# The depthwise phase of a convolution-attention kernel: PSUM banks split by image columns, and one load per matrix tile

## The chip, the cores and the metric

The kernel runs on one core of a Trainium2 chip. A core has TensorE (matrix products into the PSUM memory), VectorE and ScalarE (arithmetic between PSUM and the on-chip memory SBUF), GpSimd (here copies, and the issue of some transfers) and SyncE, SP for short, which issues the other transfers. Sixteen DMA engines move the data. Each engine runs its own list of instructions and meets the others through semaphores.

The metric is the device time of one execution in microseconds. Three executions of the kernel before took 13,769.41, 13,789.94 and 13,803.88 us; the median is 13,789.94 us.

## The reference

The input is 32 images of 192 channels of 64 x 64 pixels. Two layers follow each other, each with a residual.

```python
x = x + L0(groupnorm(x))     # window attention with depthwise convolutions
x = x + L1(groupnorm(x))     # a long 55 x 55 convolution with made filters

# L0, cut to what matters here
q, k = split(conv1x1(x, w_qk))
v = conv1x1(x, w_v)
cape = depthwise5x5(v, w_cape) + b_cape
q = windows(depthwise5x5(q, w_q5) + b_q5 + cape)
k = windows(depthwise5x5(k, w_k5) + b_k5 + cape)
out = softmax(q * SCALE @ k.T) @ windows(v)
return unwindow(out) + cape
```

The change is in the three depthwise 5 x 5 convolutions: of v (giving `cape`), of q and of k, each over all 192 channels.

## The kernel before

The program runs six phases one after the other, with a barrier of all engines between two of them: `filter_phase` makes the filters of layer 1, `project_phase` (its tiles are called `a_...`) the 1 x 1 convolutions, `depthwise_phase` (`b_...`) the 5 x 5 ones, `attention_phase` (`c_...`), `stats1_phase` (`d_...`), and `long_phase` (`e_...`) the long convolution. Tensors between phases lie in device memory.

The depthwise phase. A picture's 64 columns are taken as 32 pairs. The 128 partitions of a tile are 2 (column of the pair) x 64 (rows of the picture), and the free dimension of a `raw` tile is 32 images x 2 halves x 8 channels x 16 column pairs, 4 MB for eight channels. A half holds 16 of the 32 pairs. In that layout a 5 x 5 depthwise convolution of one channel is three 128 x 128 matrices, one for each shift d = 0, -1, 1 of the column pairs. Each matrix is cut out of a small table `w5` in device memory that a transfer lays out in SBUF as a 128 x 384 tile `t5`: row u x 64 + h of the tile is the same table read from an offset u + 6 h, so neighbouring rows overlap.

One step is one channel of one of the three tensors: 24 groups x 3 tensors x 8 channels = 576 steps. In a step:

- GpSimd keeps a ring of eight tiles `t5` filled (line 619); it refills a slot when VectorE has used it (line 625).
- ScalarE copies the tile into the layout of the three matrices in a rounded form, `th` (line 639), and the channel's 1024 columns into `xh`, 32 images x 34, whose first and last column are zero (line 640).
- VectorE subtracts to have the remainders, `tl` (line 651) and `xl` (line 654), and later, in `take`, adds the bias to the finished PSUM values and writes them over the channel's place in `raw` (line 671; line 673 adds `cape` as well).
- TensorE makes, for each shift and for each of two PSUM banks of 512 values, three products: `th` with `xh`, `th` with `xl`, `tl` with `xh` (the helper `matmul3`, lines 77 to 79). That is 3 x 2 x 3 = 18 matmuls of 512 columns.

The 1024 columns of a channel are divided over the two banks by images: bank h has images 16 h to 16 h + 15 with all their 32 column pairs (line 700). The moving operand of a matmul, read from `xh` or `xl`, is thus 16 pieces of 32 neighbouring elements, 34 apart. There are three slots of `th`, `tl`, `xh`, `xl` and PSUM, so ScalarE and VectorE can work ahead of TensorE and behind it. SP loads and stores the `raw` tiles (lines 567 to 594): v in two alternating tiles, q and k in one each. At the start it waits for the ring's last tile before it loads q and k.

The order of the work is written out by hand in each engine's list; no scheduler changes it.

Of the kernel before, what the change touches and what calls it, by code (L numbers as in the profile page):

```python
# [23 lines left out]
IMAGES, CHANNELS, HEIGHT, WIDTH = 32, 192, 64, 64  # L24
PW = 2
WP = WIDTH // PW
WH = WP // 2
HALVES = 2 * IMAGES
C8 = 8
# [28 lines left out]
FAR5, U5, LEN5 = toeplitz(K5, PAD5)  # L58
# [10 lines left out]
def view(ap, offset, dims):  # L69

    return bass.AP(tensor=ap.tensor, offset=ap.offset + offset, ap=[ap.ap[0], *dims])
# [435 lines left out]
def depthwise_phase(nc, a, qkv, qkc):  # L507
# [4 lines left out]
    STEPS = 3 * C8  # L512
    SLOTS = 3
    RING = 8
    with ExitStack() as ctx:
# [3 lines left out]
        raw = {n: sb(f"b_raw_{n}", [P, TILE]) for n in ("v0", "v1", "q", "k")}  # L519
        t5 = [sb(f"b_t{i}", [P, HEIGHT * U5]) for i in range(RING)]  # L520
# [3 lines left out]
        xh = [sb(f"b_xh{i}", [P, IMAGES, WP + 2], F32R) for i in range(SLOTS)]  # L524
# [32 lines left out]
        @block.sync  # L557
        def _(sp):
            sp.dma_start(bias[:, :], a["bias5"].partition_broadcast(P)).then_inc(b_landed, 16)
            scratch_in = {"v0": qkv[2], "v1": qkv[2], "q": qkv[0], "k": qkv[1]}  # L560
            scratch_out = {"v0": qkc[2], "v1": qkc[2], "q": qkc[0], "k": qkc[1]}

            def rows(t, g):
                return t[bass.ds(g, 1), :, :, :, :].rearrange("o p b h n -> (o p) (b h n)")

            def load(n, g):
                sp.dma_start(raw[n][:, :], rows(scratch_in[n], g)).then_inc(landed[n], 16)

            def store(n, g, k):

                sp.wait_ge(done, g * (2 * STEPS) + (2 * C8 * (k + 1) + 2 * SLOTS))
                sp.sem_inc(passed, 1)
                sp.dma_start(rows(scratch_out[n], g), raw[n][:, :]).then_inc(stored[n], 16)

            def group(g, i, m, last):

                v = f"v{i}"
                store(v, g, 0)
                store("q", g, 1)
                if not (last and i == 1):  # L580
                    sp.wait_ge(stored["q"], m * 32 + (16 * i + 16))
                    sp.sem_inc(passed, 1)
                    load("q", g + 1)
                store("k", g, 2)
                if not last:
                    sp.wait_ge(stored[v], m * 16 + 16)
                    sp.sem_inc(passed, 1)
                    load(v, g + 2)
                if not (last and i == 1):
                    sp.wait_ge(stored["k"], m * 32 + (16 * i + 16))  # L590
                    sp.sem_inc(passed, 1)
                    load("k", g + 1)

            load("v0", 0)
            sp.wait_ge(t_landed[RING - 1], 32)
            load("q", 0)
            load("k", 0)
            load("v1", 1)
            with sp.Fori(0, CG // 2 - 1) as m:
                group(m * 2, 0, m, False)  # L600
                group(m * 2 + 1, 1, m, False)
            group(CG - 2, 0, CG // 2 - 1, True)
            group(CG - 1, 1, CG // 2 - 1, True)
            for n in raw:
                sp.wait_ge(stored[n], 16 * CG if n in "qk" else 8 * CG)

        @block.gpsimd
        def _(pool):
            for t in xh + xl:
                for w in (0, WP + 1):  # L610
                    pool.memset(t[:, :, w:w + 1].bitcast(F32), 0.0).then_inc(cleared, 1)

            def load(n, r):

                row = a["w5"][bass.ds(n, 1), :]

                for u in range(PW):
                    src = bass.AP(tensor=row.tensor, offset=row.offset + u, ap=[[U5, HEIGHT], [1, HEIGHT * U5]])
                    pool.dma_start(t5[r][u * HEIGHT:(u + 1) * HEIGHT, :], src).then_inc(t_landed[r], 16)  # L619

            for r in range(RING):
                load(r, r)
            with pool.Fori(1, CG * STEPS // RING) as m:
                for r in range(RING):
                    pool.wait_ge(lo, m * (2 * RING) + (2 * r + 1 - 2 * RING))
                    pool.sem_inc(passed, 1)
                    load(m * RING + r, r)

        @block.scalar
        def _(act):  # L630
            with act.Fori(0, CG // 2) as gg:
                for j in range(2 * STEPS):
                    (tile, c), p, r = place(j), j % SLOTS, j % RING
                    if c == 0:
                        each = 16 if tile[0] == "v" else 32
                        act.wait_ge(landed[tile], gg * each + (16 if tile[0] == "v" else 16 * (j // STEPS + 1)))
                    act.wait_ge(prod, gg * (2 * STEPS) + (j + 1))
                    act.wait_ge(t_landed[r], gg * (32 * 2 * STEPS // RING) + 32 * (j // RING + 1))
                    act.activation(matrices(th[p][:, :]), toeplitz_rows(t5[r]), ACT.Copy).then_inc(hi, 1)  # L639
                    act.activation(own(xh[p]), channel(tile, c), ACT.Copy).then_inc(hi, 1)  # L640

        @block.vector
        def _(dve):
            dve.sem_inc(done, 2 * SLOTS)
            dve.wait_ge(b_landed, 16)

            def lower(gg, j):
                (tile, c), p, r = place(j), j % SLOTS, j % RING
                n = gg * (4 * STEPS) + 2 * j
                dve.wait_ge(hi, n + 1)  # L650
                dve.tensor_tensor(matrices(tl[p][:, :]), toeplitz_rows(t5[r]), matrices(th[p][:, :].bitcast(F32)),  # L651
                                  ALU.subtract).then_inc(lo, 1)
                dve.wait_ge(hi, n + 2)
                dve.tensor_tensor(own(xl[p]), channel(tile, c), own(xh[p]).bitcast(F32),  # L654
                                  ALU.subtract).then_inc(lo, 1)
                dve.wait_ge(lo, n + 2)

            def take(gg, j):

                (tile, c), p = place(j), j % SLOTS  # L660
                dve.wait_ge(prod, gg * (2 * STEPS) + (j + SLOTS + 1))
                own = bias[:, bass.ds(gg * (2 * STEPS) + j, 1)]
                if tile[0] != "v":

                    dve.wait_ge(done, gg * (4 * STEPS) + (2 * (j // STEPS * STEPS + c + 1) + 2 * SLOTS))
                for h in range(2):

                    at = lambda t: view(raw[t][:, :], h * IMAGES * C8 * WH + c * WH, [[C8 * WH, IMAGES], [1, WH]])
                    src = ps[:, p, h, :].rearrange("p (b w) -> p b w", w=WH)
                    if tile[0] == "v":  # L670
                        dve.tensor_scalar(at(tile), src, own, None, ALU.add).then_inc(done, 1)
                    else:
                        dve.scalar_tensor_tensor(at(tile), src, own, at(f"v{j // STEPS}"), ALU.add, ALU.add).then_inc(done, 1)

            def groups(gg, first):
                for j in range(2 * STEPS):
                    lower(gg, j)
                    if j:
                        take(gg, j - 1)
                    elif not first:  # L680
                        take(gg - 1, 2 * STEPS - 1)

            groups(0, True)
            with dve.Fori(1, CG // 2) as gg:
                groups(gg, False)
            take(CG // 2 - 1, 2 * STEPS - 1)

        @block.tensor
        def _(pe):
            pe.sem_inc(prod, SLOTS)  # L690
            pe.wait_ge(cleared, 4 * SLOTS)
            with pe.Fori(0, CG * STEPS // SLOTS) as m:
                n = m * SLOTS
                for p in range(SLOTS):
                    pe.wait_ge(lo, n * 2 + 2 * (p + 1))
                    pe.wait_ge(done, n * 2 + 2 * (p + 1))
                    for d in (0, -1, 1):
                        wt = slice((2 * d + 2 * FAR5) * HEIGHT, (2 * d + 2 * FAR5 + 2) * HEIGHT)
                        for h in range(2):
                            some, cols = slice(h * IMAGES // 2, (h + 1) * IMAGES // 2), slice(1 - d, 1 + WP - d)  # L700
                            last = matmul3(pe, ps[:, p, h, :], th[p][:, wt], tl[p][:, wt],
                                           xh[p][:, some, cols], xl[p][:, some, cols], start=d == 0, stop=d == 1)
                    last.then_inc(prod, 1)


# [831 lines left out]
```

## Time and profile before

| | |
|---|---|
| median of three executions | 13,789.94 us |
| the profiled execution, time / span | 13,803.88 us / 13,802.2 us |
| TensorE busy | 13,104.9 us, 95% |
| VectorE busy | 10,916.9 us, 79% |
| ScalarE busy | 8,455.5 us, 61% |
| GpSimd busy | 4,974.9 us, 36% |
| depthwise phase, first matmul to last store of VectorE | 2033.65 to 4570.75 us |

A busy share is the time in which at least one instruction of the engine is at work. Matmuls overlap one another, so the duration of one matmul is longer than the distance between two starts; the rows of a timeline give the starts. "PEclk" is the clock that TensorE was granted, as a share of 2.4 GHz. The idle time before a group of instructions is given with what ended it.

### The profile page before, as it was taken

The page shows a single profiled execution, that of the slowest core. Times are in us where ns is not written, and L with a number is a line of the kernel's source. Part 1 is how long each engine was busy: PE and PEld are TensorE (multiplying, and loading weights), DVE is VectorE, ACT ScalarE, POOL GpSimd, SP SyncE. Part 2 cuts the span into 40 slices and gives each one's busy share as a digit, 9 for nine tenths or more (in the row PEclk, how much of TensorE's full clock was granted, in tenths as well). Part 3 has the DMA queues.
Part 4 walks back from the last instruction along what each step waited for, and adds up shares of the span by engine and source line. Part 5 has one row for each costly group of instructions (what it writes and reads, how often), then busy time and mean ns, then how long its engine had stood idle before and what let it go on. Part 6 is the DMA issues. An engine that isn't in the chain of part 4 may idle for free. (4 is left out here: it accounts for less than half of the span.)

```text
span 13802.2 us, 232280 instructions
## 1 busy us (share of the span) xinstructions
PE 13104.9 (95%) x75776; PEld 11040.4 (80%) x75776; DVE 10916.9 (79%) x14129; ACT 8455.5 (61%) x11182; POOL 4974.9 (36%) x4380
## 2 busy tenths in 40 slices
PE   5888879999999899999999999969999999999999
PEld 5877877777777677777777777759999999999999
DVE  4333437777777688888888888879999999999999
ACT  4777764444444577777777777735555555555555
POOL 1111112222222466666666666623333333333332
PEclk9999989999999999999999999979999999999999
DMA  6999997778777555555555555444444444444443
GB/s 146 217 214 215 216 239 280 283 281 291 272 288 282 150 141 140 142 140 141 139 142 140 141 139 142 119 113 127 127 126 116 128 127 126 127 116 128 126 126 90
DMA packets 1946691, 2327.38 MB, mean 169 GB/s; under 512 B 44546, under 2 KB 1840834, under 8 KB 1887554
## 3 DMA queue, kind: packets, MB, share of 16 engines
q1 hardware_dynamic: 1860354, 1839.83, 46.8%
q0 software_dynamic: 86016, 484.84, 15.8%
q14 instruction: 310, 2.53, 0.1%
q8 instruction: 11, 0.18, 0.0%
HBM read 1507.09 MB, written 817.40 MB: 168 GB/s over the span
## 5 line engine op out<-in xcount | busy, mean ns | idle before, releaser
L77 PE MATMUL e_ps<-e_xh,e_th 128*128 128x480 f32 (+7 forms) x8640 | 2950.6, 342 | 69.0 <-DVE e_xl L1420 69.0
L79 PE MATMUL e_ps<-e_xh,e_tl 128*128 128x480 f32 (+7 forms) x8640 | 2959.3, 343 | 0.0
L78 PE MATMUL e_ps<-e_xl,e_th 128*128 128x480 f32 (+7 forms) x8640 | 2951.7, 342 | 0.0
L1067 DVE TENSOR_REDUCE c_nmax<-c_ps_s 128x2 f32<-128x512 f32 x2048 | 1406.9, 687 | 766.8 <-PE c_ps_s L922 713.0
L1027 ACT ACTIVATE c_prob<-c_ps_s,c_nmax 128x256 f32<-128x256 f32 x4096 | 1714.3, 471 | 409.9 <-DVE c_nmax L1067 382.2
L1358 POOL TENSOR_TENSOR e_g<-e_t 128x3777 f32<-128x3777 f32 x192 | 1246.0, 6490 | 1432.5 <-DVE e_xl L1420 1403.1
L77 PEld LDWEIGHTS e_ps<-e_xh,e_th 128*128 128x128 f32 x8640 | 1623.1, 188 | 153.9 <-DVE e_xl L1420 70.6
L78 PEld LDWEIGHTS e_ps<-e_xl,e_th 128*128 128x128 f32 x8640 | 1625.8, 188 | 86.3
L79 PEld LDWEIGHTS e_ps<-e_xh,e_tl 128*128 128x128 f32 x8640 | 1624.7, 188 | 79.5
L1390 ACT ACTIVATE e_th<-e_g 128x1920 fp32r<-128x1920 f32 x384 | 1581.7, 4119 | 5.3 <-PE e_ps L79 2.5
L1417 DVE TENSOR_TENSOR e_tl<-e_g,e_th 128x1920 fp32r<-128x1920 f32 x384 | 1523.0, 3966 | 6.3 <-ACT e_th L1390 3.2
L77 PE MATMUL b_ps<-b_xh,b_th 128*128 128x512 f32 x3456 | 1408.3, 408 | 54.0 <-DVE b_xl L654 54.0
L639 ACT ACTIVATE b_th<-b_t 128x384 fp32r<-128x384 f32 x576 | 529.3, 919 | 1488.5 <-PE b_ps L79 1448.7
L436 ACT ACTIVATE a_tok<-a_ps 128x576 f32<-128x576 f32 x1024 | 1155.0, 1196 | 448.7 <-DMA k<-a_tok 287.3
L78 PE MATMUL b_ps<-b_xl,b_th 128*128 128x512 f32 x3456 | 1404.4, 406 | 0.0
L79 PE MATMUL b_ps<-b_xh,b_tl 128*128 128x512 f32 x3456 | 1403.1, 406 | 0.0
L619 POOL DMA_DIRECT2D b_t<-in_w x1152 | 595.1, 517 | 1921.0 <-DVE b_tl L651 1810.4
L930 PEld LDWEIGHTS c_ps_p<-c_ident,c_prob 128*128 128x128 f32 x8192 | 1018.0, 140 | 280.6 <-issue 0.6
L930 PE MATMUL c_ps_p<-c_ident,c_prob 128*128 128x128 f32 x8192 | 1226.0, 272 | 0.0
L1390 ACT ACTIVATE e_th<-e_t 128x1920 fp32r<-128x1920 f32 x192 | 782.8, 4077 | 717.1 <-PE e_ps L79 665.1
L863 POOL TENSOR_TENSOR c_x1t<-c_attn,c_rcx 128x384 f32<-128x384 f32 x512 | 624.3, 1219 | 1433.7 <-DVE c_attn L1094 1428.3
L946 PE MATMUL c_ps_w<-c_probT,c_v 128*64 128x256 f32 x8192 | 1110.9, 392 | 0.6 <-issue 0.3
(150 smaller groups left out, 27515.6 us busy)
## 6 DMA issues: line engine op xcount, KB each, us to landing
e_t<-kpad POOLq DMA_DIRECT2D x384, 944.8 KB, 10.5
b_t<-in_w POOLq DMA_DIRECT2D x1152, 96.0 KB, 8.3
q<-a_tok SPq DMA_DIRECT2D x64, 1536.0 KB, 20.4
k<-a_tok SPq DMA_DIRECT2D x128, 768.0 KB, 13.7
v<-a_tok SPq DMA_DIRECT2D x64, 1536.0 KB, 17.6
b_raw_v<-v SPq DMA_DIRECT2D x24, 4096.0 KB, 25.1
b_raw_q<-q SPq DMA_DIRECT2D x24, 4096.0 KB, 14.8
b_raw_k<-k SPq DMA_DIRECT2D x24, 4096.0 KB, 24.8
```

Of the source, the lines that this page charges most:

```text
L77: pe.matmul(out, w_hi, x_hi, start=start, stop=False)
L78: pe.matmul(out, w_hi, x_lo, start=False, stop=False)
L79: return pe.matmul(out, w_lo, x_hi, start=False, stop=stop)
L436: act.activation(dst, ps[:, slot(k), :, 0:NC], ACT.Copy).then_inc(prod_free, 1)
L863: pool.tensor_tensor(pair(x1t[h][:, :], w % HW), attn[w % 2][:, :].rearrange("p (b h d) -> p b h d", b=2, h=HEADS), pair(rcx[h][:, 0, :], ...
L930: m = pe.transpose(ps_p[:, u % 2, e * TOKENS + kb * P:e * TOKENS + (kb + 1) * P], prob[:, u, e, kb * P:(kb + 1) * P], ident[:, :])
L946: m = pe.matmul(ps_w[HP * e:HP * (e + 1), 0:TOKENS], vs[p][:, kb, 2 * two + e, :], probT[two][:, e, kb, :, :].rearrange("p b t -> p (b t)" ...
L1027: act.activation(prob[:, h, b, :], ps_s[:, h % 2, b * TOKENS:(b + 1) * TOKENS], ACT.Exp, bias=nmax[:, h, b:b + 1]).then_inc(expd, 1)
L1067: dve.tensor_reduce(nmax[:, h, :], ps_s[:, h % 2, :].rearrange("p (b t) -> p b t", b=2), AX.X, ALU.max, negate=True).then_inc(maxed, 1)
L1358: pool.tensor_tensor(g[:, :], t[p][:, 0:TL55 - PW], t[p][:, PW:TL55], ALU.subtract).then_inc(g_made, 1)
L1390: act.activation(taps(th[s][:, :]), matrices(p, s), ACT.Copy).then_inc(hi, 1)
L1417: dve.tensor_tensor(taps(tl[s][:, :]), matrices(j % 2, s), taps(th[s][:, :].bitcast(F32)), ALU.subtract).then_inc(lo, 1)
```

## The change

Two things are edited in `depthwise_phase`, and nothing elsewhere. First, the two PSUM banks are divided by columns: bank h now has all 32 images with the half h of their column pairs, 16 each. `take` writes each bank to the places that answer to it. Second, a tile `t5` is loaded by one transfer of 128 rows, whose source has the offset u as a dimension of its own, in place of two transfers of 64 rows; the semaphores that count landings are counted in sixteens, where they were in thirty-twos.

```diff
@@ sync engine
             load("v0", 0)
-            sp.wait_ge(t_landed[RING - 1], 32)
+            sp.wait_ge(t_landed[RING - 1], 16)
             load("q", 0)
@@ GpSimd, load(n, r)
-                for u in range(PW):
-                    src = bass.AP(tensor=row.tensor, offset=row.offset + u, ap=[[U5, HEIGHT], [1, HEIGHT * U5]])
-                    pool.dma_start(t5[r][u * HEIGHT:(u + 1) * HEIGHT, :], src).then_inc(t_landed[r], 16)
+                src = bass.AP(tensor=row.tensor, offset=row.offset, ap=[[1, PW], [U5, HEIGHT], [1, HEIGHT * U5]])
+                pool.dma_start(t5[r][:, :], src).then_inc(t_landed[r], 16)
@@ scalar engine
-                    act.wait_ge(t_landed[r], gg * (32 * 2 * STEPS // RING) + 32 * (j // RING + 1))
+                    act.wait_ge(t_landed[r], gg * (16 * 2 * STEPS // RING) + 16 * (j // RING + 1))
@@ vector engine, take(gg, j)
-                    at = lambda t: view(raw[t][:, :], h * IMAGES * C8 * WH + c * WH, [[C8 * WH, IMAGES], [1, WH]])
+                    at = lambda t: view(raw[t][:, :], (h * C8 + c) * WH, [[2 * C8 * WH, IMAGES], [1, WH]])
@@ tensor engine
                         for h in range(2):
-                            some, cols = slice(h * IMAGES // 2, (h + 1) * IMAGES // 2), slice(1 - d, 1 + WP - d)
+                            cols = slice(1 + h * WH - d, 1 + (h + 1) * WH - d)
                             last = matmul3(pe, ps[:, p, h, :], th[p][:, wt], tl[p][:, wt],
-                                           xh[p][:, some, cols], xl[p][:, some, cols], start=d == 0, stop=d == 1)
+                                           xh[p][:, :, cols], xl[p][:, :, cols], start=d == 0, stop=d == 1)
```

On TensorE, ScalarE, VectorE and SP the same instructions stand in the same order as before; only what their operands point at differs. On GpSimd the list differs. Its list of before, at the start of the depthwise phase and in the first turn of its loop (`b_xh` and `b_xl` are the tiles whose margins are cleared, `b_t` is a tile of the ring; an ISA row ahead of a transfer is a wait or a count):

```order
L611 MEMSET b_xh 128x32 x6
L611 MEMSET b_xl 128x32 x6
L619 DMA b_t<-in_w 64x384 x16
L623 UNCONDITIONAL_BRANCH
L623 ISA
L619 ISA
L619 DMA b_t<-in_w 64x384
L619 ISA
L619 DMA b_t<-in_w 64x384
L625 REGISTER_ALU
```

The same place in the changed kernel:

```order
L611 MEMSET b_xh 128x32 x6
L611 MEMSET b_xl 128x32 x6
L617 DMA b_t<-in_w 128x1x384 x8
L621 UNCONDITIONAL_BRANCH
L621 ISA
L617 ISA
L617 DMA b_t<-in_w 128x1x384
L623 REGISTER_ALU
```

Sixteen transfers ahead of the loop became eight, and the two of each slot in the loop became one.

## Rows read from the trace of the kernel before

**Rows 1.** The page: busy time of each engine over the span.

```profile
PE 13104.9 (95%) x75776; PEld 11040.4 (80%) x75776; DVE 10916.9 (79%) x14129; ACT 8455.5 (61%) x11182; POOL 4974.9 (36%) x4380
```

**Rows 2.** Busy time by windows, in the depthwise phase.

```profile
core 0: us, PE busy (x) PEld busy (x) DVE busy (x) ACT busy (x) POOL busy (x), PEclk, DMA share, GB/s
2034.00:4560.00 2526.00, 2516.14 (x10331) 1963.10 (x10331) 1906.32 (x2294) 1075.34 (x1149) 586.20 (x1135) 1.00 0.78 280
```

**Rows 3.** Waits in the depthwise phase: total us, times, longest us.

```profile
POOL b_t L619 <- DVE b_tl L651: 1810.4, 549, 11.2
ACT b_th L639 <- PE b_ps L79: 1448.7, 573, 4.5
DVE b_raw_v L671 <- PE b_ps L79: 207.3, 192, 4.8
PE b_ps L77 <- DVE b_xl L654: 54.0, 11, 44.1
```

**Rows 4.** Timeline of TensorE in one step: start us, duration us, instruction.

```profile
3000.90 0.42 PE L77 MATMUL b_ps<-b_xh,b_th 128*128 128x512 f32 x1
...
3002.37 0.40 PE L77 MATMUL b_ps<-b_xh,b_th 128*128 128x512 f32 x1
...
3003.82 0.40 PE L77 MATMUL b_ps<-b_xh,b_th 128*128 128x512 f32 x1
...
3005.27 0.42 PE L77 MATMUL b_ps<-b_xh,b_th 128*128 128x512 f32 x1
```

**Rows 5.** Groups of instructions in the depthwise phase: busy us, mean ns, idle before.

```profile
L77 PE MATMUL b_ps<-b_xh,b_th 128*128 128x512 f32 x3456 | 1408.3, 408 | 54.0 <-DVE b_xl L654 54.0
...
L619 POOL DMA_DIRECT2D b_t<-in_w x1152 | 595.1, 517 | 1921.0 <-DVE b_tl L651 1810.4 <-issue 71.5
...
L651 DVE TENSOR_TENSOR b_tl<-b_t,b_th 128x384 fp32r<-128x384 f32 x576 | 497.8, 864 | 92.2 <-ACT b_th L639 74.5 <-issue 17.7
L671 DVE TENSOR_SCALAR b_raw_v<-b_ps,b_bias 128x512 f32<-128x512 f32 x384 | 270.7, 747 | 207.3 <-PE b_ps L79 207.3
...
L654 DVE TENSOR_TENSOR b_xl<-b_raw_k,b_xh 128x1024 fp32r<-128x1024 f32 x192 | 234.3, 1220 | 0.0
```

**Rows 6.** Timeline of TensorE in the attention and the long phase.

```profile
6000.29 0.40 PE L921 MATMUL c_ps_s<-c_kz_hi,c_q_lo 128*128 128x512 f32 x1
6000.53 0.39 PE L922 MATMUL c_ps_s<-c_kz_lo,c_q_hi 128*128 128x512 f32 x1
6000.76 0.60 PE L930 MATMUL c_ps_p<-c_ident,c_prob 128*128 128x128 f32 x4
...
12000.10 0.29 PE L77 MATMUL e_ps<-e_xh,e_th 128*128 128x288 f32 x1
...
12000.50 0.39 PE L77 MATMUL e_ps<-e_xh,e_th 128*128 128x512 f32 x1
...
12001.19 0.37 PE L77 MATMUL e_ps<-e_xh,e_th 128*128 128x480 f32 x1
```

**Rows 7.** Busy time by windows, in the attention and the long phase.

```profile
5000.00:6000.00 1000.00, 991.22 (x6543) 719.25 (x6541) 819.23 (x1756) 757.37 (x1753) 605.23 (x584) 1.00 0.54 138
...
11000.00:12000.00 1000.00, 1000.00 (x5571) 946.88 (x5570) 978.06 (x620) 571.91 (x248) 309.51 (x123) 1.00 0.48 123
```

**Rows 8.** The matrix tiles `b_t`: time from issue to landing.

```profile
DMA to landing us min/median/max: 2.5/8.3/24.9
```

**Rows 9.** Timeline at the start of the depthwise phase, all engines.

```profile
2013.60 8.33 POOL L619 DMA_DIRECT2D b_t<-in_w  x16
2030.52 0.86 ACT L639 ACTIVATE b_th<-b_t 128x384 fp32r<-128x384 f32 x1 [39.82 <-DMA b_raw_v<-v]
...
2034.12 0.33 SPq L567 DMA_DIRECT2D b_raw_q<-q  x1
```

## The prediction

> **What bounds the kernel now.** I read the page first: TensorE is busy 95% of the span, VectorE 79% [rows 1]. An average over six phases decides nothing, so I took the phase that the diff touches, the depthwise one, from the first to nearly the last of its matmuls. There TensorE is busy 2516 of 2526 us at a granted clock of 1.00, its 2.4 GHz level, VectorE 1906, ScalarE 1075, GpSimd 586, and the DMA engines 0.78 [rows 2]. The waits of that phase say the same: ScalarE and GpSimd wait for matmuls or for VectorE's subtraction, and TensorE waits 54 us in all, 44.1 of them its very first wait [rows 3]. So between 2034 and 4569 us TensorE never starves, and the phase's length is the number of matmuls times the distance between two starts. The reader should not take the 406 ns that the groups give as a matmul's price: the matmuls overlap. The price is the distance of the starts. One channel step is 18 matmuls; its first starts at 3000.90 and the next step's first at 3005.27, so 4.37 us or 242.8 ns each [rows 4]. Its three shifts take 1.47, 1.45 and 1.45 us [rows 4]. The count is 3 x 3456 = 10,368 [rows 5].
>
> **The change part by part.** *The matmuls' moving operand.* Their number, their 512 columns, their weights and their order stay as they are. What changes is how the 512 columns lie in the tile: 16 runs of 32 neighbouring elements before, 32 runs of 16 after, with gaps between the runs in both. No row of before shows runs of 16, so I bound the price from the nearest rows. Matmuls of 512 columns whose moving operand is one unbroken run exist in two other phases: the long convolution spaces three of them over 12000.50 to 12001.19, 230 ns each, and the attention's two over 6000.29 to 6000.76, 235 ns each [rows 6]. All stand at clock 1.00 [rows 2, 7]. So the broken operand costs 242.8 - 235 = 7.8 to 242.8 - 230 = 12.8 ns more per matmul, with 16 runs; the middle is 10.3 ns, or 0.64 ns for each run. Is that excess paid per run, or once for an operand in pieces? Two readings speak for per run. First, the part of a matmul that does not grow with its columns is small: 288 unbroken columns take (12000.50 - 12000.10) / 3 = 133 ns [rows 6], so from 288 to 512 the distance grows by 0.444 ns a column, and 133 - 288 x 0.444 leaves 5 ns as fixed. Second, the excess depends a little on where the runs begin: the shift-0 block is 0.02 us longer than the other two [rows 4], although part of that is the step's first matmul. Taking it per run, 32 runs cost another 10.3 ns: 253.1 ns a matmul, 4.56 us a step, and 10,368 x 10.3 ns = +107 us. The ends are 10,368 x 7.8 = +81 and 10,368 x 12.8 = +133 us. From below, the operand in pieces could cost the same however many pieces there are, which is 0; I see no reason for a gain, as no run becomes longer. From above, all of 242.8 - 512 / 2.4 = 29.5 ns could belong to the 16 runs, which gives +306 us, but the unbroken rows lie 17 to 22 ns over 213 too [rows 6], so that end is far. I take +107, the row-based middle.
>
> None of it is hidden: TensorE is the engine that everything waits for in this phase [rows 3]. What is late next is nothing. VectorE's step is 864 + 1220 + 2 x 747 = 3.58 us [rows 5], under both 4.37 and 4.56.
>
> *The matrix loads.* GpSimd now issues one transfer of 128 rows for a tile instead of two of 64. Before, 1152 issues cost 595 us of GpSimd [rows 5], 517 ns each; GpSimd waits 1810 us for VectorE in the same phase [rows 3], so a saving of up to half is worth 0 here. One issue of 128 rows is not in the trace; its bounds are 0.52 us (as one of 64) and 1.03 us (as two), and at either GpSimd has some 3 us per step to spare. The landing: a reload is issued when a slot's matrix has been split and is needed eight steps, 8 x 4.37 = 35 us, later; the landings of before are 8.3 us in the median and 24.9 at most [rows 8]. The bytes are the same, so I cost this at 0; the cover ends if a landing passes about 30 us.
>
> *The start of the phase.* The issues end at 2013.60 + 8.33 = 2021.93 us, and ScalarE's first work waits for the first 4 MB tile until 2030.52 [rows 9]. If half of the 8.33 us goes, that tile still decides: 0. The waits that are recounted from 32 to 16 go with it: SP's first q load leaves at 2034.12 and has until step 8, some 35 us later [rows 9].
>
> *VectorE's store.* Each `take` still moves 512 elements in runs of 16, now 1024 bytes apart and not 512. Its price lies between 747 ns, as before, and the 1220 ns of a subtraction of twice its size [rows 5]. The step has 4.37 - 3.58 = 0.79 us of cover, 0.39 us for each of two. At 747 ns it costs 0; at 1220 ns the step would be VectorE's 4.52 us and 576 x 0.15 = +86 us longer, though not beside the forecast's 4.56 us, which covers it. I take 747 ns, the row of the same instruction, so 0.
>
> **The sum.** The profiled execution took 13,803.88 us for a span of 13,802.2; +107 makes 13,911. That execution is the slowest of the three runs shown, 14 us over their median of 13,789.94, so the median of after should be 13,790 + 107 = 13,897; I say 13,900.
>
> **The rivals.**
> - *One price for an operand in pieces, whatever their number.* Not slower. In its favour: both kernels use the same two-level pattern, and the d = -1 and d = +1 blocks cost the same 1.45 us though their runs begin at different places [rows 4]. Against: the small fixed part, 5 ns, of the unbroken rows. Its place is the distance between matmul starts; it gives 242.8 ns again and +0, 13,790 us. It decides as long as the distance stays under 247 ns, because 4 ns x 10,368 is 41 us, 0.3% of the run, about what a measurement of this kernel can tell from no change. The Trainium skill's page "TensorE: Matmul & The Clock Gate" (Back-to-back issue gap) has a warm gap that follows from the number of columns alone, N / 2.4 plus 2.5 ns; by that rule this rival holds. The trace disagrees with its figure, 216 ns for 512, since 230 to 243 ns stand in the rows.
> - *Only an element alone at the edge of a piece costs.* In the shift-0 block the runs begin one element off, so each run has one end of a single element; with twice as many runs there are twice as many ends. The price is at most the 0.02 us that this block is longer, once more per step: 576 x 0.02 = +12 us, 13,802 us, no measurable change. Against it: blocks at shift -1 and +1, whose pieces end in twos and fours, are also 7 to 12 ns over the unbroken rows. The Trainium skill's page "SBUF — State Buffer" (Door 1, its note on 16-byte lines) says that a line needs two hits for full bandwidth and that a move to a new line costs; by that rule shift 0 alone gets dearer, which is this rival. Rows 4 show the right sign and too small a size.
> - *Everything over 213 ns is the runs'.* +306 us, 14,096 us. Against it stand the unbroken rows.
> - *The loads or the stores become the bound*: a 128-row transfer landing after 30 us, or a `take` over 747 + 390 = 1137 ns. ScalarE would then wait for a landing, or TensorE for `done`. Each 0.1 us over the cover costs 58 us over 576 steps. Nothing in the rows points there.
> - *Faster.* It would need 4 ns less per matmul, or 41 us elsewhere; the start has at most 8 us and is covered.
>
> **How the numbers follow.** Per run: 0.56, with its own range of +81 to +155 (the ends above, with room for pieces that cost more when short), 13,870 to 13,945. One price: 0.25. Edges alone: 0.08. All the excess: 0.05. Loads or stores: 0.02. Faster: 0.04. Slower by over 0.3% is 0.56 + 0.05 + 0.02 = 0.63; within is 0.25 + 0.08 = 0.33; faster is 0.04. The range must take in the two cases without change, so it goes from 13,775, a little under the median, to 13,950; left out are the 0.05 above, most of the 0.04 and 0.02, and some spread.
>
> **What would show it.** Right: starts in the depthwise phase about 253 ns apart, a step of 4.56 us, TensorE still waiting for nothing, and the other phases as long as before. The first rival: 243 ns and a phase of the same length. The edge rival: shift 0 alone longer. Wrong in the cover: a wait of ScalarE for `b_t`, or of TensorE for VectorE inside the phase. The two lines of GpSimd should show 576 issues and a longer wait for VectorE, and no time gained from it.

## The result and the profile after

The changed kernel takes 14,184.82 us, the median of four executions (14,161.61 to 14,193.97), where the kernel before takes 13,791.73 us in the same comparison. The ratio is 1.0285, with a 95% interval of 1.0266 to 1.0303: 393 us slower, more than three times the 107 us that were forecast and outside the range. The profiled execution of the changed kernel took 14,058.98 us, less than that median. Its projection phase, which the change does not touch, ended 154 us sooner than in the profiled execution of before: the first load of a matrix tile is issued at 1859.33 us, where [rows 9] have 2013.60. The other four executions have no trace, so it is not shown that this is the whole reason. The two profiles are therefore compared inside the depthwise phase.

That phase by windows, from the first matmul to nearly the last (the columns are those of [rows 2]):

```profile
1878.00:4826.00 2948.00, 2804.86 (x10357) 2032.46 (x10358) 1908.38 (x2302) 1062.68 (x1152) 447.35 (x568) 0.97 0.70 241
```

VectorE and ScalarE do what they did and GpSimd issues less, in 422 us more. TensorE has become dearer and idler: its busy time went from 2516 to 2805 us, what is left beside it from 10 to 143 us, and the granted clock from 1.00 to 0.97. The waits of the phase from 2000 us on, so without its first 120 us (waiting engine and line, whom it waited for, us in total, times, longest us), to be read beside [rows 3]:

```profile
POOL b_t L617 <- DVE b_tl L649: 2071.3, 475, 11.0
ACT b_th L637 <- PE b_ps L79: 1413.3, 470, 8.0
ACT b_th L637 <- DMA b_t<-in_w: 391.4, 36, 15.2
DVE b_tl L649 <- ACT b_th L637: 160.9, 29, 7.0
PE b_ps L77 <- DVE b_xl L652: 140.6, 38, 6.0
```

The third line is new. ScalarE waits for matrix tiles, 36 times in this stretch and 38 times (429.8 us, 32.2 of them its very first wait) in the whole phase, and it passes the wait on: VectorE waits for ScalarE, TensorE for VectorE. The tiles' time from issue to landing, which was 2.5/8.3/24.9 us in [rows 8], now reads:

```profile
DMA to landing us min/median/max: 6.2/12.0/47.6
```

And the timeline of TensorE between two stalls, as [rows 4] (start us, duration us): one step, from its first matmul to the next step's.

```profile
3000.72 0.43 PE L77 MATMUL b_ps<-b_xh,b_th 128*128 128x512 f32 x1
3000.99 0.43 PE L78 MATMUL b_ps<-b_xl,b_th 128*128 128x512 f32 x1
...
3005.49 0.43 PE L77 MATMUL b_ps<-b_xh,b_th 128*128 128x512 f32 x1
```

Eighteen matmuls take 4.77 us, 265 ns each, where [rows 4] had 242.8. That is 22 ns x 10,368 = +228 us. From the first matmul to the end of VectorE's last store the phase went from 2537 to 2950 us, +413, so some 185 us are not the matmuls' distance. They come from the stalls. TensorE's waits after its first one went from 10 us (54.0 less 44.1 in [rows 3]) to the 140.6 us above, which is 131 us more. Some 54 us are left. They fit the lower clock: behind a stall the starts are 0.43 us apart and not 0.265, as here, where the granted clock is 0.50.

```profile
2045.91 0.63 PE L79 MATMUL b_ps<-b_xh,b_tl 128*128 128x512 f32 x1
2046.34 0.63 PE L77 MATMUL b_ps<-b_xh,b_th 128*128 128x512 f32 x1
```

The mean clock gives only an upper end for this: 0.03 of 2948 us is 88 us, but it counts time in which TensorE was idle, and a matmul at half the clock takes 0.43 us, less than twice 0.265.

Where a stall lies is seen in the second group. ScalarE's line of time, and the windows around it:

```profile
2026.21 1.05 ACT L638 ACTIVATE b_xh<-b_raw_q 128x1024 fp32r<-128x1024 f32 x1
2041.77 0.86 ACT L637 ACTIVATE b_th<-b_t 128x384 fp32r<-128x384 f32 x1 [14.51 <-DMA b_t<-in_w]
2042.53 1.04 ACT L638 ACTIVATE b_xh<-b_raw_q 128x1024 fp32r<-128x1024 f32 x1
2051.56 0.86 ACT L637 ACTIVATE b_th<-b_t 128x384 fp32r<-128x384 f32 x1 [7.98 <-DMA b_t<-in_w]
```

```profile
2012.00:2036.00 24.00, 24.00 (x93) 17.39 (x92) 16.70 (x21) 6.43 (x7) 3.94 (x5) 1.00 1.03 347
2036.00:2060.00 24.00, 15.21 (x47) 10.83 (x46) 9.18 (x11) 7.07 (x8) 2.36 (x3) 0.79 0.75 230
```

In the first window the DMA engines are full (share 1.03): SP has issued the 4 MB tile of v at 1999.02 and that of k at 2012.08, and the matrix tiles wait among them. In the second TensorE runs dry and comes back with a mean clock of 0.79, that is partly at its lower level of 1.2 GHz. The timeline of ScalarE shows the same at 2168 and 2290 us, once a group.

### The profile page after: what moved, and what is told of

Its sections match the earlier page's. It is cut to its first block and busy times, and to the rows that moved or that the text cites. A ratio compares the mean times of both kernels' runs of the same rounds, so it can differ in the third digit from the quotient of the medians.

```text
span 14057.3 us, 230568 instructions
## 1 busy us (share of the span) xinstructions
PE 13382.5 (95%) x75776; PEld 11097.1 (79%) x75776; DVE 10912.7 (78%) x14129; ACT 8450.3 (60%) x11182; POOL 4846.6 (34%) x3804
## 5 line engine op out<-in xcount | busy, mean ns | idle before, releaser
L77 PE MATMUL b_ps<-b_xh,b_th 128*128 128x512 f32 x3456 | 1510.8, 437 | 177.1 <-DVE b_xl L652 177.1
L79 PE MATMUL b_ps<-b_xh,b_tl 128*128 128x512 f32 x3456 | 1509.7, 437 | 0.0
L78 PE MATMUL b_ps<-b_xl,b_th 128*128 128x512 f32 x3456 | 1507.4, 436 | 0.0
L617 POOL DMA_DIRECT2D b_t<-in_w x576 | 453.9, 789 | 2472.4 <-DVE b_tl L649 2168.6
```

The lines of the kernel that those rows point to most:

```text
L77: pe.matmul(out, w_hi, x_hi, start=start, stop=False)
L78: pe.matmul(out, w_hi, x_lo, start=False, stop=False)
L79: return pe.matmul(out, w_lo, x_hi, start=False, stop=stop)
```

## The experiments

They ran beside the kernel before on three chips on which that takes 13,635 to 13,638 us and its projection phase is as short as in the profile just shown. On one of them the changed kernel was run once more:

> The changed kernel itself, beside the kernel before on the chip of the other experiments, where the projection phase ahead of the changed one is some 150 us shorter. Theory: the change does not touch that phase, so the difference is again about 390 us: 14,030 us. With the split alone at +210 and the one load alone at +336, the two together are less than their sum, 546, as longer steps give the loads more time. Rival: the difference depends on the chip and is another one here, by more than 60 us.

Measured: 14,032.92 us, ratio 1.0288 (1.0273 to 1.0304), +396 us, 40 waits of ScalarE for tiles (431.6 us, beside the 38 and 429.8 above). The difference is the same there.

**One half of the change at a time.** The split alone takes the changed kernel and gives it the two loads back, and with them the counts of the semaphores:

```diff
-                src = bass.AP(tensor=row.tensor, offset=row.offset, ap=[[1, PW], [U5, HEIGHT], [1, HEIGHT * U5]])
-                pool.dma_start(t5[r][:, :], src).then_inc(t_landed[r], 16)
+                for u in range(PW):
+                    src = bass.AP(tensor=row.tensor, offset=row.offset + u, ap=[[U5, HEIGHT], [1, HEIGHT * U5]])
+                    pool.dma_start(t5[r][u * HEIGHT:(u + 1) * HEIGHT, :], src).then_inc(t_landed[r], 16)
```

> The banks are split by columns as in the changed kernel, but each matrix tile is loaded by two transfers as before. Theory: two separate costs add up, the matmuls' distance (265 ns in the changed kernel, 243 before) and late matrix loads; this kernel has the first alone: 265 ns a matmul, +22 x 10,368 = about +230 us, 14,020 us, and ScalarE never waits for b_t. Rival: the loads come late because of the split (other places of VectorE's stores, other times of the big transfers): then this kernel is as slow as the changed one, 14,185 us, with the same waits for b_t.

Measured: 13,848.43 us, ratio 1.0156 (1.0139 to 1.0173), +210 us. ScalarE never waits for a matrix tile, a step takes 4.77 us as in the changed kernel, and the phase's clock is 1.00. The rival falls: the split does not delay the loads.

The load alone is the opposite edit, the kernel before with the one transfer of three levels:

> The banks are split by images as before, but each matrix tile is loaded by one transfer of 128 rows. Theory: the one transfer is cut into about 400 packets instead of 128 and lands late while the 4 MB tiles of v and k are loaded; matmuls 243 ns apart as before, ScalarE waits for b_t once or twice in each of the 24 groups, and because eight steps are only 35 us here (38 in the changed kernel) the loss is at least the changed kernel's 190 us: +190 to +250 us, 13,980 to 14,040 us. Rival: the loads alone cost nothing, 13,790 us.

Measured: 13,974.64 us, ratio 1.0252 (1.0235 to 1.0269), +336 us, more than expected. Its matmuls are 243 ns apart as before. Its waits, in the form of [rows 3]:

```profile
ACT b_th L637 <- PE b_ps L79: 1261.1, 480, 8.1
ACT b_th L637 <- DMA b_t<-in_w: 561.6, 46, 32.9
DVE b_tl L649 <- ACT b_th L637: 373.9, 45, 67.6
PE b_ps L77 <- DVE b_xl L652: 296.5, 54, 37.2
```

Here TensorE loses more than in the changed kernel, 296.5 against 177.1 us in the whole phase (of each, some 37 are the start), and the clock over the phase is 0.95. The tiles land as late, 47.6 us at most, but eight steps are 35 us and not 38. So the costs of the two halves, 210 and 336, are not additive: together they cost 396. That the slower matmuls of the split give the late loads more time fits ScalarE's waits for tiles, 561.6 us here and 431.6 in the changed kernel, but was not tested by itself.

**Is it the landing?** The changed kernel with twice the slots:

```diff
-    RING = 8
+    RING = 16
```

> The changed kernel with 16 slots in the ring of matrix tiles instead of 8. Theory: a landing of up to 48 us fits into 16 steps of 4.76 us (76 us), so the waits for b_t go and the time is that of the split alone, about 14,020 us. Rival: the engines that carry the transfers are full for longer than that or the loss is elsewhere (a lower clock, VectorE): the time stays near 14,185 us.

Measured: 13,868.51 us, ratio 1.017 (1.0153 to 1.0187). The landings are as late as before, and nothing waits for them but the start:

```profile
DMA to landing us min/median/max: 6.3/15.1/47.2
```

```profile
ACT b_th L637 <- PE b_ps L79: 1697.8, 573, 6.6
ACT b_th L637 <- DMA b_t<-in_w: 32.6, 1, 32.6
```

This is 20 us above the split alone (13,848.43), where the changed kernel is 184 us above it. So nearly all that the one load costs beside the split is this wait; where the 20 us come from was not found.

**Why do they land late?** In a stretch of 2300 us, from 2000 to 4300 us (for before 2200 to 4500), the queue of GpSimd's transfers moved this many packets, in the kernel before, the changed kernel and the one that follows here (kind, packets, MB, share of 16 engines):

```profile
q0 software_dynamic: 50169, 102.85, 17.9%
```

```profile
q0 software_dynamic: 163764, 89.13, 18.8%
```

```profile
q0 software_dynamic: 33489, 102.93, 16.5%
```

By the tiles moved in each stretch (the MB over 0.1966 MB) these are 96, some 360 and 64 packets a tile. Most of those that the changed kernel adds are small: over all queues 145,972 packets are under 512 bytes, where the kernel before has 18,798. The third kernel asks whether the many packets and the late landing are due to one transfer of 128 rows or to its source of three levels. It is the one-load kernel with another source:

```diff
-                src = bass.AP(tensor=row.tensor, offset=row.offset, ap=[[1, PW], [U5, HEIGHT], [1, HEIGHT * U5]])
+                src = bass.AP(tensor=row.tensor, offset=row.offset, ap=[[2, P], [1, HEIGHT * U5]])
```

> The kernel before with one transfer of 128 rows for a tile whose source has two levels in place of three (128 rows, 2 elements apart, so the matrices hold other values and the convolution is not computed); bytes, rows and issues are those of the one-load kernel. Theory: the third level of the source makes the transfer 368 packets in place of 96, most under 512 bytes, and these land late; with two levels there are about 96 again, landings stay under 30 us and ScalarE does not wait for b_t: time as before, 13,640 us. Rival: one transfer of 128 rows lands late whatever its source: 13,975 us and the same waits.

Measured: 13,642.56 us in one execution, beside 13,634.63 us, no wait of ScalarE for tiles, and

```profile
DMA to landing us min/median/max: 3.2/7.6/16.5
```

One transfer of 128 rows need not land late: here the latest takes 16.5 us. The many packets and the late landing go with the source of three levels. (The distance of the source rows, 2 elements and not 6, was changed with it and not tested by itself.)

Why three levels are slow can be seen where nothing but a matrix tile moves. The first row is the changed kernel, the second the third kernel; the last two numbers are the busy share of the 16 DMA engines and the GB/s:

```profile
2185.20:2186.80 1.60, 1.60 (x8) 1.15 (x7) 0.71 (x1) 0.00 (x0) 0.79 (x1) 1.00 0.13 52
1943.80:1945.00 1.20, 1.20 (x6) 0.95 (x5) 0.92 (x2) 0.98 (x2) 0.00 (x0) 1.00 0.61 136
```

0.13 of 16 is two engines at work at a time, 0.61 is ten. So the tile of three levels moves through some two engines. That the slowest level of its source has two items fits this, and was not varied. Its quickest landing takes 6.2 us where that of two levels takes 3.2, and at 52 GB/s its 0.1966 MB are an estimated 3.8 us of data even alone; beside the 4 MB tiles, with the DMA engines full, those two have other work as well. That fits landings of 47.6 us. So do the added packets, and no run separates the two.

**What does a matmul's distance follow?** Four kernels, which do not compute the convolution, measured six forms of the moving operand each; a form is read by three matmuls of every step, and a step's first matmul is known from ScalarE, which goes on when the last one of the step before has ended. First:

```diff
-                            some, cols = slice(h * IMAGES // 2, (h + 1) * IMAGES // 2), slice(1 - d, 1 + WP - d)
+                            first, stride, runs, length = FORMS[d, h]
+                            cut = lambda t: view(t[p][:, :, :], first, [[stride, runs], [1, length]])
                             last = matmul3(pe, ps[:, p, h, :], th[p][:, wt], tl[p][:, wt],
-                                           xh[p][:, some, cols], xl[p][:, some, cols], start=d == 0, stop=d == 1)
+                                           cut(xh), cut(xl), start=d == 0, stop=d == 1)
```

> The kernel before, whose matmuls read the moving tile in six different forms, one for each shift and bank (they read other elements, so the convolution is not computed): one run of 512 from element 0; one run of 512 from element 1; 16 runs of 32, 34 apart, as before; 16 runs of 32, 48 apart, each run beginning at a multiple of 64 bytes; 32 runs of 16, 34 apart, as in the changed kernel; 32 runs of 16, 32 apart, each at a multiple of 64 bytes. Theory of pieces (each new run costs, the shorter the run the more): 232, 232, 243, 243, 265, 265 ns. Rival, theory of edges (a run costs by the 64-byte lines that it touches beyond its own length): 232, 232, 243, 232, 265, 232 ns. Rival, equal price for each run: 232, 232, 243, 243, 253, 253.

The timeline of TensorE (every third matmul; the six forms begin at 3002.27 in the order of the text, and the next step at 3006.61):

```profile
3002.27 0.40 PE L77 MATMUL b_ps<-b_xh,b_th 128*128 128x512 f32 x1
...
3002.97 0.39 PE L77 MATMUL b_ps<-b_xh,b_th 128*128 128x512 f32 x1
...
3003.66 0.41 PE L77 MATMUL b_ps<-b_xh,b_th 128*128 128x512 f32 x1
...
3004.39 0.40 PE L77 MATMUL b_ps<-b_xh,b_th 128*128 128x512 f32 x1
...
3005.10 0.42 PE L77 MATMUL b_ps<-b_xh,b_th 128*128 128x512 f32 x1
...
3005.89 0.41 PE L77 MATMUL b_ps<-b_xh,b_th 128*128 128x512 f32 x1
...
3006.61 0.40 PE L77 MATMUL b_ps<-b_xh,b_th 128*128 128x512 f32 x1
```

The differences over three are 233, 230, 243, 237, 263 and 240 ns. The fifth and the sixth form have the same 32 runs of 16 and differ in where these lie: 263 against 240. The fifth is the form of the changed kernel, and stands near its 265 in a kernel that is otherwise the one before. So my theory of pieces falls, and so does the equal price for each run. The edges theory was nearest; f2 and f3 asked how wide its line is.

> The kernel before with six other forms of the moving operand (it reads other elements, so the convolution is not computed): 8 runs of 64, 68 apart; 16 runs of 32, 33 apart; 32 runs of 16, 32 apart, all beginning in the middle of a 64-byte line; the same, all beginning one element past a line's start; 64 runs of 8, 16 apart, each inside one line; 64 runs of 8, 17 apart, half of them over a line's end. Theory of lines, from the first six forms (a run of 16 that stays in its line took 240, one that does not 265): 236, 243, 265, 265, about 250, over 280 ns. Rival, pieces of under some size cost, wherever they lie: the two forms of 16 both near 240 and the two forms of 8 equal.

Measured, in the order of the text: 233, 233, 243, 280, 236 and 280 ns. Runs that begin in the middle of a 64-byte line cost 243 and not 265, so a line is not 64 bytes.

> The kernel before with six more forms (the convolution is not computed): 16 runs of 32, 48 apart, beginning 1, 4, 8 and 15 elements past the start of a 64-byte line; 32 runs of 16, 32 apart, beginning 4 and 15 elements past. Theory of lines: each of the four has three lines a run and takes 243 or a little more, the two others 265, alike for every offset. Rival, it is the 16-byte or 32-byte step that counts: offsets 4 and 8 take the 237 and 240 of the aligned forms, and only 1 and 15 cost.

Measured: 253, 237, 233, 255, 239 and 279 ns. The rival holds: beginning 4 or 8 elements on is free, 1 or 15 is not. Four elements are 16 bytes. Counting the 16-byte lines that the 512 elements touch, the forms fall on a line of 1.5 ns each, which f4 tested on forms not yet seen:

> The kernel before with six forms that were not measured yet (the convolution is not computed), to test a count: a matmul's distance follows the number of 16-byte lines (four elements) that its 512 elements touch, two neighbouring pieces that share a line counting it once. From the forms so far: 128 lines 230 to 240 ns, 132 lines 233, 136 lines 243, 144 lines 253 to 257, 160 lines 280, so 231 + 1.5 ns for each line over 128. Runs of 32: 36 apart, 128 lines, 232 to 237; 35 apart, 140 lines, 249. Runs of 16: 17 apart, 136 lines, 243; 18 apart, 144 lines, 255; 20 apart, 128 lines, 232 to 240; 33 apart, 152 lines, 267. Rival, pieces: the four forms with 32 runs of 16 are alike, 263 to 280, and the two with 16 runs of 32 alike, 243. Rival, 64-byte lines: 20 and 17 apart cost as much as 18 apart.

```profile
2999.51 0.40 PE L77 MATMUL b_ps<-b_xh,b_th 128*128 128x512 f32 x1
...
3000.21 0.41 PE L77 MATMUL b_ps<-b_xh,b_th 128*128 128x512 f32 x1
...
3000.96 0.41 PE L77 MATMUL b_ps<-b_xh,b_th 128*128 128x512 f32 x1
...
3001.68 0.42 PE L77 MATMUL b_ps<-b_xh,b_th 128*128 128x512 f32 x1
...
3002.45 0.41 PE L77 MATMUL b_ps<-b_xh,b_th 128*128 128x512 f32 x1
...
3003.17 0.43 PE L77 MATMUL b_ps<-b_xh,b_th 128*128 128x512 f32 x1
...
3003.96 0.40 PE L77 MATMUL b_ps<-b_xh,b_th 128*128 128x512 f32 x1
```

| form (runs x length, distance) | lines | 231 + 1.5 per line over 128 | measured, ns |
|---|---|---|---|
| 16 x 32, 36 | 128 | 231 | 234 |
| 16 x 32, 35 | 140 | 249 | 248 |
| 32 x 16, 17 | 136 | 243 | 242 |
| 32 x 16, 18 | 144 | 255 | 257 |
| 32 x 16, 20 | 128 | 231 | 241 |
| 32 x 16, 33 | 152 | 267 | 261 |
| kernel before: 16 x 32, 34 | 136 | 243 | 243 |
| changed kernel: 32 x 16, 34; shifts 0 / -1, 1 | 160 / 144 | 263 in the mean | 265 |

(The measured numbers are means over some 40 steps of the timeline, and the rows shown are one step.) Both rivals fall: 32 runs of 16 stand between 241 and 261 ns by their distance alone, and 17 and 20 apart are cheaper than 18. The count is a good guide and not exact: the four forms whose runs of 16 all begin on a line (128 lines) take 239 to 243 ns where 231 are counted, and 64 runs of 8, 17 apart, touch 176 lines and take 280 in place of 303. The fifth form of f1 touches 144 lines, for which 255 ns are counted, and takes 263. Nor do the two kinds of shift of the changed kernel, 160 and 144 lines, stand apart by the 24 ns that the count gives; the three shifts take 266, 265 and 264 ns. Only their mean fits, so for these forms something beside the count is at work that the runs leave open.

**Two kernels from that.** The first puts the images 48 elements apart, so that shift 0 begins on a line:

```diff
-        xh = [sb(f"b_xh{i}", [P, IMAGES, WP + 2], F32R) for i in range(SLOTS)]
+        xh = [sb(f"b_xh{i}", [P, IMAGES + 1, ROW], F32R) for i in range(SLOTS)]    # ROW, LEFT = 48, 16
...
-                            some, cols = slice(h * IMAGES // 2, (h + 1) * IMAGES // 2), slice(1 - d, 1 + WP - d)
+                            cut = lambda t: view(t[p][:, :, :], h * IMAGES // 2 * ROW + LEFT - d, [[ROW, IMAGES // 2], [1, WP]])
```

> The kernel before with the images of xh and xl 48 elements apart in place of 34, the columns from element 16 on, so that the runs of shift 0 begin at a multiple of 64 bytes and those of the other shifts one element beside it. Theory of lines: shift 0 goes from 244 to 237 ns and the others stay at 243: 576 x 6 x 7 = 24 us less, 0.2%. Rival, every run beside a line's start costs more when it is beside it by one element: the others get slower and the time is the same or up to 30 us more. Rival, no effect of the place: no change.

Measured: 13,690.95 us, ratio 1.0042 (1.0028 to 1.0055), slower by 56 us. Shift 0 is 236 ns, the others 254 and 256: 128 lines, and 144 twice. The first rival holds, as the count of 16-byte lines would have it, but its loss is above the 30 us that it was given.

The second lets two neighbouring images share one zero column:

```diff
-        xh = [sb(f"b_xh{i}", [P, IMAGES, WP + 2], F32R) for i in range(SLOTS)]
+        xh = [sb(f"b_xh{i}", [P, IMAGES * ROW + 1], F32R) for i in range(SLOTS)]    # ROW = WP + 1
...
-                            some, cols = slice(h * IMAGES // 2, (h + 1) * IMAGES // 2), slice(1 - d, 1 + WP - d)
+                            cut = lambda t: view(t[p][:, :], h * IMAGES // 2 * ROW + 1 - d, [[ROW, IMAGES // 2], [1, WP]])
```

> The kernel before with the images of xh and xl 33 elements apart in place of 34: one zero column stands between two images and serves both. The two banks are divided by images as before. Theory of lines: 132 in place of 136 lines for every shift, 233 to 237 ns in place of 243, 6 to 10 ns less in each of 10,368 matmuls, 60 to 100 us less: about 13,550 us where the kernel before takes 13,635, 0.6% faster. VectorE's 3.58 us a step still fit under 18 x 233 ns = 4.20 us. Rival: VectorE or ScalarE become slower on rows that begin at odd places and take the gain: no change.

Measured: 13,581.02 us, ratio 0.9959 (0.9945 to 0.9972): 56 us faster than the kernel before, and the best version that was run. It is a little under the expected gain. Two steps of it:

```profile
2999.97 0.40 PE L77 MATMUL b_ps<-b_xh,b_th 128*128 128x512 f32 x1
...
3004.26 0.40 PE L77 MATMUL b_ps<-b_xh,b_th 128*128 128x512 f32 x1
```

4.29 us for 18 matmuls are 238 ns, where 132 lines give 237; 4.8 ns x 10,368 = 50 us.

## Why the prediction was wrong

The direction was forecast, and the place of the larger part; the size was not, by two steps.

*What bounds the phase* was read rightly: TensorE, and nothing else, in the kernel before. One reading of it was wrong. The step does not begin at 3000.90. ScalarE's copy for a coming step is released by a step's last matmul:

```profile
3001.40 0.41 PE L79 MATMUL b_ps<-b_xh,b_tl 128*128 128x512 f32 x1
...
3001.64 0.41 PE L77 MATMUL b_ps<-b_xh,b_th 128*128 128x512 f32 x1
...
3001.84 0.91 ACT L639 ACTIVATE b_th<-b_t 128x384 fp32r<-128x384 f32 x1 [2.51 <-PE b_ps L79]
```

The matmul of 3001.40 ends at 3001.81 and ScalarE goes on at 3001.84, so the step begins at 3001.64. Its length stands, but the block that was called shift 0 and looked 0.02 us longer was half shift 1 and half shift 0. The second reason for a price per run rested on that, and so did the price of the edge rival.

*The moving operand* is the term that was mis-sized: +10.3 ns a matmul were taken, +22 were measured (265 against 243), so +107 us should have been +228; the split alone measured +210. The step that failed is sharing the excess of before evenly over its 16 runs. The forms show that it is not paid per run but by the places of the runs, for which the 16-byte lines are a fair count: before touches 136 where an unbroken operand touches 128, and the change makes it 149 in the mean, as short runs that begin off a line add one each. From [rows 4] and [rows 6], 10.3 ns for 8 lines, the same rows would have given 13.3 lines x 1.3 = 17 ns, +178 us, had the lines been counted. The upper bound, 306 us, held. The reason from the unbroken rows was also worked out a little wrong: 230 and 133 ns give 0.433 ns a column and 8 ns as fixed, not 0.444 and 5, which changes neither the sum nor the choice.

*The matrix loads* were costed at 0 with the words that the cover ends at about 30 us of landing. They landed at up to 47.6, so the cover ended. What failed is the step from "the bytes are the same" to a cost of 0; the source's third level was in the diff and was not priced. The sign that was named for this case, a wait of ScalarE for `b_t`, is what the profile shows. The rival got 0.02, and it is worth 186 us beside the split (396 - 210) and 336 alone. GpSimd's issue took 789 ns, within its bounds, and its time indeed cost nothing.

*VectorE's store* at 747 ns was right: lines 668 and 670 take 746 and 747. *The start* was right to about a microsecond, but by luck: ScalarE's first copy comes 18.1 us after GpSimd's first issue, and came 16.9 us after it in [rows 9]. That the first 4 MB tile still decides did not hold. In the changed kernel the last thing that this copy waits for is a matrix tile:

```profile
1877.44 0.86 ACT L637 ACTIVATE b_th<-b_t 128x384 fp32r<-128x384 f32 x1 [32.20 <-DMA b_t<-in_w]
```

*The rivals.* One price for an operand in pieces is refuted by every form: the same 512 columns take from 230 to 280 ns. The rule of the Trainium skill's page "TensorE: Matmul & The Clock Gate" (Back-to-back issue gap), a gap from the columns alone, which the page states for an isolated matmul, does not hold for these operands. The edges were given 0.08 and +12 us; the ends of the runs were the right place to look, but ends of two elements cost as well as single ones (f4's runs 18 apart, 257 ns), and the price was wrong. The rule of the Trainium skill's page "SBUF — State Buffer" (Door 1, the note on 16-byte lines) agrees with the runs in its line of 16 bytes and in that a move to a new line costs. I had read only its half on lines with a single hit; the runs show some 1.5 ns for every line more, those with two hits too.

## What to carry to other kernels

Price a strided operand of TensorE by counting the 16-byte lines that it touches, with the alignment of every run, and compare with a matmul of the same columns from the same trace. A padding of odd length that lets neighbouring rows share a line can be cheaper than a rounder one. When a transfer is merged, look at its source's levels, at the packets of its queue and at the share of the DMA engines that it keeps busy alone: half the issues can be four times the packets through fewer engines, and the ring that held them before may no longer do.

## What the runs showed of the hardware

- A matmul of 512 columns in fp32r at the 2.4 GHz level is spaced by 230 to 280 ns by the places of its moving operand alone: 230 to 243 ns with 128 or 129 lines of 16 bytes, 266 to 280 with 160.
- One element of misalignment of 32-element runs costs 18 ns a matmul (235 to 253), four elements none (237).
- At the 1.2 GHz level (granted clock 0.50) the runs' length makes no difference that shows: the matmuls of the changed kernel are 0.43 us apart there (2045.91 to 2046.34), and so are those of the kernel before at its phase's start (2034.67 to 2035.10).
- A transfer of 128 rows from a source of three levels became some 360 packets, kept 0.13 of the DMA engines busy alone, and landed after up to 47.6 us beside 4 MB transfers (48.4 in the second run of the changed kernel); from a source of two levels it is 64 packets, a share of 0.61 and 16.5 us.
- A landing that ScalarE awaits for 14.5 us leaves TensorE idle for some 9 of 24 us and at a mean clock of 0.79 over these 24. Over the phase of the changed kernel the waits come to 131 us more than before, and the remainder that fits the lower clock to some 54, as worked out above.
